# A Mamba-2 layer with a feed-forward block on eight cores: C of every group as one fp32 product, another order for dt's chain and the first scores, x in two transfers, no unread products

**Profiler page.** The page is one execution under the profiler, slowest core; times in us unless marked ns, Lnnn a source line. Parts: engine busy times, 40 slices in busy tenths (PEclk is TensorE's granted clock), DMA queues, the critical chain, the costliest instruction groups (busy, mean ns, idle before and its releaser), DMA issues.

```text
span 495.1 us, 6970 instructions; the slowest of 8 cores (490.1 to 495.1 us)
## 1 busy us (share of the span) xinstructions
PE 475.5 (96%) x2439; PEld 369.2 (75%) x2439; DVE 345.3 (70%) x547; ACT 316.0 (64%) x550; POOL 280.3 (57%) x173
## 2 busy tenths in 40 slices
PE   6899799999999999999999999999999999997995
PEld 2587587888888888877888888788878888763553
DVE  1599769757585758575856687487747766878842
ACT  2778569886977695779576977597776743331110
POOL 1456766894769486848666769658755463200000
PEclk9999999999999999999999999999999999997998
DMA  7566795588388748955798599947862631559200
GB/s 198 165 177 218 223 285 178 181 255 280 107 280 265 240 116 255 285 200 169 234 294 264 192 270 320 315 167 226 264 206 73 190 107 44 182 156 293 91 0 21
DMA packets 35602, 98.87 MB, mean 200 GB/s; under 512 B 3696, under 2 KB 10480, under 8 KB 34416
## 3 DMA queue, kind: packets, MB, share of 16 engines
q1 hardware_dynamic: 35424, 98.29, 63.3%
q10 hardware_dynamic: 144, 0.13, 0.1%
HBM read 98.08 MB, written 0.33 MB: 199 GB/s over the span
## 4 chain that ended last, share of the span: by engine, by line
PE 74%; issue 11%; DVE 8%; ACT 3%; DMA 2%; POOL 2%; SPq 0%; POOLq 0%; DVEq 0%
PE bank L84 15%; PE bank L86 14%; PE bank L85 14%; PE bank L1066 10%; PE bank L1034 8%; PE bank L997 5%; PE bank L1038 5%; DMA w_raw<-in_w_tiles 2%; DVE conv L581 2%; PE bank L1053 1%; POOL attn L887 1%; DVE attn L781 1%; POOL w_lo L859 1%; PE bank L986 1%; DVE attn L606 1%
## 5 line engine op out<-in xcount | busy, mean ns | idle before, releaser
L859 POOL TENSOR_TENSOR w_lo<-w_raw,w_hi 128x1024 fp32r<-128x1024 f32 x71 | 175.1, 2467 | 75.0 <-ACT w_hi L419 75.0
L581 DVE SCALAR_TENSOR_TENSOR conv<-bank,par,conv 128x511 f32<-128x511 f32 (+2 forms) x192 | 143.1, 746 | 6.7 <-ACT conv L424 2.2
L84 PE MATMUL bank<-x_hi,w_hi 128*128 128x512 f32 (+1 forms) x312 | 125.2, 401 | 3.7 <-DVE conv L581 2.1
L86 PE MATMUL bank<-x_hi,w_lo 128*128 128x512 f32 (+1 forms) x312 | 119.8, 384 | 0.0
L85 PE MATMUL bank<-x_lo,w_hi 128*128 128x512 f32 (+1 forms) x312 | 119.5, 383 | 0.0
L621 DVE TENSOR_TENSOR x_tok<-bank,w_tab 128x512 f32<-128x512 f32 x64 | 44.0, 687 | 83.6 <-PE bank L997 83.4
L424 ACT ACTIVATE conv<-bank,par 128x512 f32<-128x512 f32 x64 | 49.5, 774 | 79.9 <-PE bank L86 79.9
L419 ACT ACTIVATE w_hi<-w_raw 128x1024 fp32r<-128x1024 f32 x71 | 74.3, 1047 | 3.4 <-DMA w_raw<-in_w_tiles 3.4
L1034 PEld LDWEIGHTS bank<-x_tok,attn 128*128 128x128 f32 x384 | 52.7, 191 | 27.2 <-issue 25.4
L84 PEld LDWEIGHTS bank<-x_hi,w_hi 128*128 128x128 f32 x312 | 59.1, 189 | 14.1 <-POOL w_lo L859 3.1
L86 PEld LDWEIGHTS bank<-x_hi,w_lo 128*128 128x128 f32 x312 | 58.8, 188 | 12.3
(11 more groups left out here) (133 smaller groups left out, 626.7 us busy)
## 6 DMA issues: line engine op xcount, KB each, us to landing
w_raw<-in_w_tiles SPq DMA_DIRECT2D x72, 512.0 KB, 5.1
f_raw<-in_w_ffn SPq DMA_DIRECT2D x48, 448.0 KB, 5.4
wo_raw<-in_w_out SPq DMA_DIRECT2D x58, 256.0 KB, 5.1
attn<-cum_rows SPq DMA_DIRECT2D x8, 1024.0 KB, 8.3
w_early<-in_w_ffn SPq DMA_DIRECT2D x4, 896.0 KB, 9.9
attn<-in_w_ffn SPq DMA_DIRECT2D x4, 896.0 KB, 16.3
w_middle<-in_w_ffn SPq DMA_DIRECT2D x2, 896.0 KB, 7.6
x_tok<-in_w_ffn SPq DMA_DIRECT2D x2, 896.0 KB, 9.6
```

The source lines that it names most:

```text
L84: nc.tensor.matmul(dst, st_hi, mv_hi, start=first, stop=False)
L86: return nc.tensor.matmul(dst, st_lo, mv_hi, start=False, stop=last)
L581: return nc.vector.scalar_tensor_tensor(out=acc, in0=src[:, lo - d:lo - d + n], scalar=scale, in1=acc, op0=ALU.mult, op1=ALU.add)
L859: nc.gpsimd.tensor_tensor(w_lo[t % SPLIT][:, :], w_raw[t % RAW], w_hi[t % SPLIT][:, :].bitcast(F32), ALU.subtract).then_inc(w_lo_done, 1)
```

**Timings so far.**

| | us |
|---|---|
| median of 3 runs (lowest to highest) | 512.64 (496.52 to 513.1) |
| profiled execution, its own time | 496.88 |
| its span, slowest core | 495.1 |
| spans of the cores | 490.1 to 495.1 |
| busy: TensorE, VectorE, ScalarE, GpSimd | 475.5, 345.3, 316.0, 280.3 |
| granted TensorE clock, mean per core | 0.989 to 0.999 |

**Computes.**

```python
proj = einsum('bsd,ed->bse', x, in_proj_w)     # gate | hs, B, C | dt
hBC  = silu(causal_conv4(hBC) + conv_b)        # hs: 128 heads x 64; B, C: 8 groups x 128
dt   = clip(softplus(dt + dt_bias), 0, 100)
A_dt = dt * -exp(A_log); A_cum = cumsum(A_dt) within chunks of 128 tokens
# Y_diag: (C B^T) * exp(A_cum[l] - A_cum[s]), l >= s, times hs * dt
# Y_off : C times the states of the chunks before, times exp(A_cum)
g    = (Y_diag + Y_off + hs * D) * silu(gate)
out  = (g * rsqrt(mean over the group(g*g) + eps) * norm_w) @ out_proj_w.T
x    = layernorm(x + out)
# W = mean_w + mean(|w - mean_w|) * sign(w - mean_w) for w1, w2, w3
x    = layernorm(x + (silu(x @ W1.T) * (x @ W3.T)) @ W2.T)
```

**Patch.**

- C of a group: the C half of the weights comes by a transfer of its own into `wc`, is neither rounded nor split, and is multiplied as one fp32 product with `x_c`, an unrounded copy of the last 132 tokens of x that GpSimd makes. For the groups, ScalarE's w_hi and GpSimd's w_lo cover 512 columns, not 1024.
- dt: |dt + bias| is read straight from the product's bank; dt + bias itself is formed on VectorE beside it; exp(A_log) goes first, and the rounding of unit 1's weights stands behind Exp and Tanh. The small table of dt's parameters is loaded by ScalarE's queue.
- First scores: the clamp moves from VectorE (one operation over 2048 columns) to GpSimd (four over 512), in two steps of two quarters each; the weighting moves one step back, behind the table's copy; in that step ScalarE's Silu goes ahead of the decays, and its tap behind them.
- x arrives in two transfers (a quarter, then three quarters), and the first matmul of dt and the first rounding wait for the first only.
- The three products of constants at the start, which nobody reads, are left out.
- Near the end, the forming of feed-forward weights on VectorE is spread otherwise: 3 units ahead of the last sums (before 1), 1 behind them (4), 4 behind the variance (3).

```diff
+    wc = [sb(f"wc{i}", [P, HID]) for i in range(RAW)]
+    x_c = sb("x_c", [P, KD, CW])
     wo_raw = [sb(f"wo_raw{i}", [P, HID]) for i in range(WO)]
...
+    def cols_of(t):
+        return slice(0, HID if SEQ[t] < G else TILE)
...
             if t == RAW:
-                sp.wait_ge(pe_w, 1)
+                sp.wait_ge(pe_proj, 1)
             elif t > RAW:
                 sp.wait_ge(w_lo_done, t - RAW)
-            sp.dma_start(w_raw[t % RAW], w_tiles[SEQ[t]]).then_inc(ld_w[t % RAW], 16)
+            sp.dma_start(w_raw[t % RAW][:, cols_of(t)], w_tiles[SEQ[t]][:, cols_of(t)]).then_inc(ld_w[t % RAW], 16)
+            if SEQ[t] < G:
+                load_wc(SEQ[t])
...
+        def load_wc(gi):
+            if gi >= RAW:
+                sp.wait_ge(pe_w, SLOT[gi - RAW] + 1)
+            sp.dma_start(wc[gi % RAW][:, :], w_tiles[gi][:, HID:TILE]).then_inc(ld_wc[gi % RAW], 16)
...
         sp.dma_start(wdt_raw[:, :], w_dt).then_inc(ld_wdt, 16)
-        sp.dma_start(xs[:, :, :], xT).then_inc(ld_x, 16)
+        sp.dma_start(xs[:, 0, :], xT[:, 0, :]).then_inc(ld_x0, 16)
+        sp.dma_start(xs[:, 1:KD, :], xT[:, 1:KD, :]).then_inc(ld_x, 16)
         load_w(0)
         load_w(1)
-        sp.dma_start(dtp[:, :], dt_par).then_inc(ld_dtp, 16)
         load_w(2)
...
                 sp.wait_ge(x_lo_done, KD)
-                sp.wait_ge(pe_w, 1)
+                sp.wait_ge(pe_proj, 1)
+                sp.wait_ge(x_c_done, 1)
                 load_cum(0)
...
                 act.wait_ge(pe_w, t - SPLIT + 1)
-            nc.scalar.activation(w_hi[t % SPLIT][:, :], w_raw[t % RAW], ACT.Copy).then_inc(w_hi_done, 1)
+            at = cols_of(t)
+            nc.scalar.activation(w_hi[t % SPLIT][:, at], w_raw[t % RAW][:, at], ACT.Copy).then_inc(w_hi_done, 1)
...
                 nc.scalar.activation(scores[gi % 2], scores[gi % 2], ACT.Relu).then_inc(clamp_done, 1)
-            act.wait_ge(clamp_done, gi + 1)
+                act.wait_ge(clamp_done, gi)
+            else:
+                act.wait_ge(clamp0_done, HPG // 4)
             nc.scalar.activation(scores[gi % 2], scores[gi % 2], ACT.Exp, scale=-1.0).then_inc(exp_done, 1)
...
-        act.wait_ge(ld_x, 16)
+        nc.scalar.dma_start(dtp[:, :], dt_par).then_inc(ld_dtp, 16)
         for k in range(KD):
+            act.wait_ge(ld_x if k else ld_x0, 16)
             nc.scalar.activation(x_hi[:, k, :], xs[:, k, :], ACT.Copy).then_inc(x_hi_done, 1)
-        split_hi(1)
...
         act.wait_ge(ld_dtp, 16)
+        nc.scalar.activation(a_exp, dtp[:, 1:2], ACT.Exp).then_inc(a_exp_done, 1)
+        act.wait_ge(a_exp_done, 1)
+        nc.scalar.activation(a_neg, a_exp, ACT.Copy, scale=-1.0).then_inc(a_exp_done, 1)
         act.wait_ge(dt_mm, 1)
-        nc.scalar.activation(z[:, :], ps_dt[:, :], ACT.Identity, bias=dtp[:, 0:1]).then_inc(z_done, 1)
-        act.wait_ge(z_done, 1)
-        nc.scalar.activation(ab, z[:, :], ACT.Abs).then_inc(ab_done, 1)
+        nc.scalar.activation(ab, ps_dt[:, :], ACT.Abs, bias=dtp[:, 0:1]).then_inc(ab_done, 1)
         act.wait_ge(ab_done, 1)
...
         nc.scalar.activation(tanh_t[:, :], ab, ACT.Tanh, scale=0.5).then_inc(tanh_done, 1)
-        nc.scalar.activation(a_exp, dtp[:, 1:2], ACT.Exp).then_inc(a_exp_done, 1)
-        act.wait_ge(a_exp_done, 1)
-        nc.scalar.activation(a_neg, a_exp, ACT.Copy, scale=-1.0).then_inc(a_exp_done, 1)
+        split_hi(1)
         act.wait_ge(lost_done, 1)
...
         for i in range(STEPS):
-            if i == slot(0) + 1:
-                act.wait_ge(ld_par, 16)
-            if 1 <= i <= UNITS:
+            if 1 <= i <= UNITS and i != EXP_SLOTS[0] + 1:
                 tap3(i - 1)
-            if i == EXP_SLOTS[0]:
+            gi = group_of(i, 1)
+            if gi is not None:
+                c_tap3(gi)
...
+            burst = i == EXP_SLOTS[0]
+            if burst:
+                silu(i - 2)
+                c_silu(SEQ[i - 2])
                 decays()
...
                 nc.scalar.activation(ecum_t[:, :], cum_t[:, :], ACT.Exp).then_inc(ecum_done, 1)
-            gi = group_of(i, 1)
-            if gi is not None:
-                c_tap3(gi)
...
-            if i == EXP_SLOTS[0]:
                 split_hi(i + 2)
+                act.wait_ge(ld_par, 16)
+                tap3(i)
                 exp_scores(0)
...
                 gate(q)
-            if 2 <= i <= UNITS + 1:
+            if 2 <= i <= UNITS + 1 and not burst:
                 silu(i - 2)
             gi = group_of(i, 2)
-            if gi is not None:
+            if gi is not None and not burst:
                 c_silu(gi)
-            if i + 2 < UNITS and i != EXP_SLOTS[0]:
+            if i + 2 < UNITS and not burst:
                 split_hi(i + 2)
...
+        dve.wait_ge(ld_dtp, 16)
+        dve.wait_ge(ab_done, 1)
+        nc.vector.tensor_scalar(z[:, :], ps_dt[:, :], dtp[:, 0:1], None, ALU.add).then_inc(z_done, 1)
         dve.wait_ge(u_done, 1)
...
         dve.wait_ge(l1p_done, 1)
-        dve.wait_ge(share_done, 1)
+        dve.wait_ge(z_done, 1)
         nc.vector.scalar_tensor_tensor(out=dt_raw[:, :], in0=z[:, :], scalar=0.0, in1=lnw, op0=ALU.max, op1=ALU.add).then_inc(sp_done, 1)
...
                 scale_rows()
-                weigh_scores(0)
             if i == EXP_SLOTS[0] + 1:
...
                 dve.wait_ge(tab_done, 1)
-            if i == EXP_SLOTS[0] - 1:
-                dve.wait_ge(diff0_done, HPG // 4)
-                nc.vector.tensor_scalar(scores_flat[0], scores_flat[0], 0.0, None, ALU.max).then_inc(clamp_done, 1)
+                weigh_scores(0)
             gi = scores_at(i, -1)
...
         at = 2 * (HALF_STEP - 1 - FORM_FIRST)
-        form(range(at, at + 1))
+        form(range(at, at + 3))
         read_sums(PARTS - 1)
         gated(PARTS - 1)
-        form(range(at + 1, at + 5))
+        form(range(at + 3, at + 4))
         mean_square(G - 1)
...
         nc.vector.tensor_scalar(var, mv[:, 1:2], EPS, None, ALU.add).then_inc(ln_var, 1)
-        form(range(at + 5, at + 8))
+        form(range(at + 4, at + 8))
...
             pool.wait_ge(w_hi_done, t)
-            nc.gpsimd.tensor_tensor(w_lo[t % SPLIT][:, :], w_raw[t % RAW], w_hi[t % SPLIT][:, :].bitcast(F32),
+            at = cols_of(t)
+            nc.gpsimd.tensor_tensor(w_lo[t % SPLIT][:, at], w_raw[t % RAW][:, at], w_hi[t % SPLIT][:, at].bitcast(F32),
                                     ALU.subtract).then_inc(w_lo_done, 1)
...
             nc.gpsimd.tensor_tensor(at, own, at, ALU.subtract).then_inc(diff0_done, 1)
+            pool.wait_ge(diff0_done, k + 1)
+            nc.gpsimd.tensor_scalar(at, at, 0.0, None, ALU.max).then_inc(clamp0_done, 1)
...
         pool.sem_inc(const_done, 1)
+        pool.wait_ge(ld_x0, 16)
+        pool.wait_ge(ld_x, 16)
+        nc.gpsimd.tensor_copy(x_c[:, :, :], xs[:, :, OWN - HALO:S]).then_inc(x_c_done, 1)
         split_lo(1)
...
                 split_lo(i + 2)
-            if i == EXP_SLOTS[0] - 2:
-                for k in range(HPG // 4):
-                    first_diffs(k)
+            if i in (EXP_SLOTS[0] - 2, EXP_SLOTS[0] - 1):
+                for k in range(2):
+                    first_diffs(2 * (i - EXP_SLOTS[0] + 2) + k)
             if f_unit(i - 1) is not None:
...
             pe.wait_ge(ld_w[0], 16)
-            for half, dst, x in ((0, ps_proj_of(0)[:, :], xs), (1, ps_c_of(0)[:, 0:CW], xs[:, :, OWN - HALO:S])):
-                for k in range(KD):
-                    last = nc.tensor.matmul(dst, blk(w_raw[0], half, k), x[:, k, :], start=k == 0, stop=k == KD - 1)
-                last.then_inc((pe_proj, pe_w)[half], 1)
+            for k in range(KD):
+                last = nc.tensor.matmul(ps_proj_of(0)[:, :], blk(w_raw[0], 0, k), xs[:, k, :], start=k == 0, stop=k == KD - 1)
+            last.then_inc(pe_proj, 1)
...
                 pe.wait_ge(gT_done, quads_before(t, GT_LAG))
-            hi, lo = w_hi[t % SPLIT], w_lo[t % SPLIT]
+            if gi == 0:
+                pe.wait_ge(x_c_done, 1)
+            pe.wait_ge(ld_wc[gi % RAW], 16 * (gi // RAW + 1))
             for k in range(KD):
-                last = mm3(nc, ps_c_of(gi)[:, 0:CW], blk(hi, 1, k), blk(lo, 1, k), x_hi[:, k, OWN - HALO:S],
-                           x_lo[:, k, OWN - HALO:S], k == 0, k == KD - 1)
+                last = nc.tensor.matmul(ps_c_of(gi)[:, 0:CW], wc[gi % RAW][:, k * P:(k + 1) * P], x_c[:, k, :], start=k == 0,
+                                        stop=k == KD - 1)
             last.then_inc(pe_w, 1)
...
-        def unread(dst, n):
-            for _ in range(n):
-                nc.tensor.matmul(dst[:, :], mask[:, 0:P], mask[:, :], start=True, stop=True)
...
-        pe.wait_ge(const_done, 1)
-        unread(ps_gate, 3)
...
         pe.wait_ge(ld_wdt, 16)
-        pe.wait_ge(ld_x, 16)
         for k in range(KD):
+            pe.wait_ge(ld_x if k else ld_x0, 16)
             last = nc.tensor.matmul(ps_dt[:, :], wdt_raw[:, k * P:(k + 1) * P], xs[:, k, :], start=k == 0, stop=k == KD - 1)
...
```

(12 more changed lines are left out.)

**After the run.** Run time went up by 0.64%.

| | before | changed |
|---|---|---|
| median of 16 runs each, us (lowest to highest) | 497.62 (496.34 to 566.75) | 501.35 (496.96 to 567.65) |
| ratio, with its 95% interval | | 1.0064 (1.0036 to 1.0092) |
| profiled execution, its own time, us | 496.88 | 498.76 |
| spans of the cores, mean, us | 492.8 | 494.6 |
| busy: TensorE, VectorE, ScalarE, GpSimd, us | 475.5, 345.3, 316.0, 280.3 | 472.2, 342.8, 312.6, 276.4 |

The change makes the kernel slower by 0.64%, about 3 us, where 5 us less were forecast. The ratio rests on 10 runs of before and 12 of the changed kernel; the others, slowed by a lower granted clock, are left out. In 4 of these 12 the slowest two cores still had a mean clock of 0.978 to 0.983 and took 500.6 to 502.0 us. The other eight have a median of 498.3 us, 1.3 us above the 497.0 us of the ten of before.

The account below looks back on a forecast made before the run. TensorE was taken to set the time from 57.5 us, with VectorE full from 46 to 52 us. Terms 3.4 + 1.5 - 1 + 2 = 5.9 us, taken as 5 off 496.9 for overlap: 492 us, 80% range 486 to 508.

Parts of the forecast that it names:

- The clamp: First scores, 46 to 57.5 us: moving it from VectorE to GpSimd wins back most of 3.4 us, at most 4.0 us.
- the strongest way to the other side: First pairs: GpSimd delivers w_lo late, TensorE waits 3 us more and starts at the lower clock; 500 us, no chance given.
- dt's chain against the low clock: Start: dt's chain not behind unit 1's rounding wins 1 to 2 us; lower clock without unread products costs 1 us.
- C as one product: C's product, seven groups: one fp32 product saves 0.3 us each, about 2 us of TensorE, all where it is full.
- The end: Weights formed near the end of the kernel: counted as zero.

**Why the prediction was wrong.**

**The main cause.** The kernel became slower (ratio 1.0064, interval 1.0036 to 1.0092) because three parts of the change delay the stage before TensorE is full. The mark for this is VectorE's product with the token scales for the ninth pair of heads, "the ninth pair" below: it starts at 104.1 us and not at 99.5 us, in the mean of the cores. The three parts are the clamps of the first scores on GpSimd, the missing unread products, and the transfers issued just ahead of the store of the running sum. With all three undone, and all the rest of the change kept, the ninth pair starts at 99.9 us and the kernel takes 0.9953 of the time before (0.9942 to 0.9964). Undone one by one they give back 1.6, 2.1 and 1.1 us of the ninth pair's 4.6 us (0.5, 1.8 and 0.8 us by the median of the cores), together 4.2 us (3.1 us). Two traces of the same code differ by 0.9 us at this mark, so that the three together and the unread products are shown, while the shares of the clamps and of the store are uncertain. This is the cause of the 1.8 us by which the mean span of the cores grew in the traces; about half of the measured 0.64% comes besides from four runs in which two cores had a lower mean clock, which stays open (below).

**The clamp: the step that failed, in its sign.** The prediction counted the clamp's 3.4 us on VectorE, the busiest engine of the stretch, as won, and let GpSimd pay for the clamps with the halved w_lo of groups 1 to 4. These take 1.29 us and not 2.35 us each, 4.2 us less in all, but they are done before the broadcast load lands. What stands behind the clamps on GpSimd are w_lo of units 6 and 7, whole ones. The clamps cost GpSimd 1.5 us each, 6.0 us in all, against 3.41 us in one piece on VectorE, of which only about 1.1 us was VectorE's own work (an estimate: on every core its end lay 1.08 to 1.09 us behind that of the w_lo that had started just before it). The differences between the clamps take another 4.2 us; GpSimd is busy without a pause from 37.8 to 52.8 us on the slowest core. w_lo of unit 7 ended at 51.1 us, 7.1 us later than before, in the mean of the cores, and VectorE, rid of its clamp, was busy for only 4.28 of the 6 us from 46 to 52 us. With the clamp back on VectorE w_lo ended 4.0 us earlier, but only 1.6 us of this reached the ninth pair (0.5 us by the median), for VectorE then became the one waited for. So the move won nothing of the 3.4 us, and by these traces lost a little. The prediction had named this as the strongest way to the other side: w_lo late, TensorE waiting 3 us more and at the lower clock, 500 us. It came about in kind and nearly in size, with 3.0 us more idle time and 1.1 us more at the low clock before the ninth pair, though the clamps are only one of its three causes. With only the clamps, the differences' two steps and the later weighting put into the kernel before, the ninth pair came 7.1 us late, and there ScalarE's exp, in its old place ahead of a Silu, waited 7.0 us for the clamps, and TensorE 5.5 us for that Silu. The full change puts that Silu ahead of the exp, which the prediction did not price; it may keep most of this loss away, but this reordering was not run by itself, so its share is not shown.

**dt's chain against the low clock: mis-sized.** The prediction gave the new order of dt's chain 1 to 2 us and charged 1 us for leaving out the three unread products. With these products put back, the running sum was done at 22.4 us against 23.5 us before, so the order gives about 1.1 us (two traces of the same code differ by 0.4 us here). Without them, passes of the dt product took 0.92 us and not 0.46 us, it ended 2.0 us later than before (14.9 against 12.9 us), and the running sum at 24.2 us, 0.8 us later than before. With the products put back the ninth pair came 2.1 us earlier: they were worth twice the 1 us charged. What was missed beside the size is the second reader of the delay: TensorE's own products stand behind the dt product in order, so its first product in three parts (hi*hi, hi*lo, lo*hi) started 1.9 us later (19.0 against 17.1 us). By the Trainium skill ("TensorE: Matmul & The Clock Gate", section "What's actually happening") the throttled state is the default one and activity releases it; the two runs that differ in these products alone agree, with 5.49 and 2.84 us for the same six passes on core 4.

**The store: not in the prediction.** The transfer of C's weights apart from B's puts one more wait into SyncE's queue, and the weights of unit 5 came free behind it, within 1 us of the store of 64 KB. The store then took 4.6 us and not 2.8, in the mean of the cores, and the broadcast load behind it landed 2.6 us later than before (35.5 against 33.0 us). The weights of unit 7 landed 4.7 us later (43.5 against 38.8 us), though issued only 0.5 us later. With unit 5's weights issued behind the store it took 1.9 us, the broadcast landed 1.4 us earlier and the ninth pair started 1.1 us earlier (0.8 us by the median). With all three parts undone unit 7's weights still landed at 41.0 us, so a part of their delay is not the store's, and its cause stays open. In the kernel before and in the changed one the store landed 0.2 us after unit 5's weights (medians of the cores, 26.1 and 25.9 us; 28.9 and 28.7 us). The Trainium skill ("DMA: Bandwidth & Descriptors", section "Queues, rings and completion order") has each DMA engine take its descriptors in ring order, and the trace agrees with this order.

**C as one product: right in size, small in worth.** The prediction took 0.3 us for the C product of each of seven groups, 2 us in all, and put all of it where TensorE is full. But four of these groups lie ahead of that stage. TensorE's work up to the ninth pair fell from 76.1 to 74.7 us, 1.4 us for the four groups in it, so some 0.35 us each; the three groups behind gave 0.35 us together, not 0.9: the stretch from the ninth pair to the last sums went from 339.4 to 339.05 us on every core. The halved rounding and w_lo made ScalarE and GpSimd less busy (312.6 against 316.0 us, 276.4 against 280.3 us), without a gain that a mark shows. Even in the kernel with the three parts undone, with 2.1 us less work, the ninth pair did not start earlier than before (99.9 against 99.5 us): idle time (6.5 against 5.4 us) and the low clock (2.1 against 0.9 us) took it. TensorE's longest waits there are for VectorE.

**The end: counted as zero, worth 1.2 us.** Two formings of weights moved into VectorE's wait for the last sums, and three fewer behind them, took the stretch from these sums to the first mean from 7.6 to 6.4 us. Alone on the kernel before, this order gave the same 6.4 us, and its two shortest times lay 0.8 us below that kernel's median. Beside it TensorE fell to the low clock near 450 us on two cores and not on seven. The part behind the first mean took 42.2 us on every core that did not fall, and in the mean 42.6 us against 43.8 us before. In the six traces with the new order 19 of 48 cores fell, so that some of these 1.2 us may be the order's doing and some chance. Then 4.6 - 0.4 - 1.2 - 1.2 = 1.8 us, which is what the mean span grew by.

What stays open: four of the changed kernel's twelve runs in the ratio had two cores with a mean clock of 0.978 to 0.983, which is worth some 5 us to these runs and is about half of the 0.64%. No run here shows whether the change makes them more frequent; the kernel before, on another chip, had six cores at 0.973 to 0.978 in its run of 503.7 us.

**What to carry to other kernels.**

Before work is moved from a full engine to one with slack, look at what stands behind its new place in that engine's order, and at what releases it: slack averaged over a stretch is not slack between two operations that others wait for. An operation on another engine is priced by rows of that engine, not by those of the engine it leaves; and a long row beside a busy neighbour may be mostly a wait, as the clamp's was, which its end against the neighbour's shows. A transfer that becomes free earlier or is cut in two can end up just ahead of a small store that a chain waits for; read the queue's order around such a store, and the work that keeps TensorE busy ahead of its first product, as parts of the change.

**What the runs showed of the hardware.**

- GpSimd's clamp of 128 x 512 fp32 values by one constant took 1.48 to 1.50 us on most cores (1.6 us in four of 32), longer than its difference of two tensors of that size (1.03 to 1.09 us in most). VectorE clamped four times as many in 3.35 to 3.42 us, most of which was a wait for GpSimd.
- Passes at half speed ahead of TensorE's first products do not show in the clock column. The stretch from 9 to 16 us on core 4, changed kernel and the one with the unread products back, in this order:

```profile
9.00:16.00 7.00, 5.84 (x7) 2.52 (x8) 1.89 (x3) 2.28 (x6) 0.62 (x1) 1.00 0.82 266
```

```profile
9.00:16.00 7.00, 6.32 (x16) 2.73 (x15) 4.57 (x8) 4.87 (x10) 1.11 (x2) 1.00 0.64 215
```

  The clock column says 1.00 in both, with 7 matmul instructions in one and 16 in the other. The trace's records of the granted clock begin only at 15.92 us on this core in the changed kernel and at 8.44 us with the products back, and the column counts the time without a record as 1.00. On core 3 of the changed kernel they begin at 11.56 us, and there the passes' spacing falls from 0.85 to 0.43 us. So durations have to be read there.
- Where a w_lo on GpSimd and a clamp or weighting on VectorE overlapped, the one that started second ended a fixed time after the first had ended, whenever it had started. VectorE's clamp ended 1.08 to 1.09 us after the w_lo that it had started behind (32 cores of four kernels); the weighting, 2.29 us where it started alone, ended 2.15 us after the w_lo in most and took up to 3.68 us. A w_lo that started during a clamp or a weighting ended 2.2 to 2.3 us after it, took up to 4.4 us, and 2.35 us alone. A w_lo that had started first took 2.34 to 2.42 us, as if alone. Core 0 with the clamp back on VectorE:

```profile
40.99 2.35 POOL L883 TENSOR_TENSOR w_lo<-w_raw,w_hi 128x1024 fp32r<-128x1024 f32 x1
41.07 3.35 DVE L804 TENSOR_SCALAR attn<-attn 128x2048 f32<-128x2048 f32 x1 [1.95 <-POOL attn L911]
```

  The Trainium skill ("Trainium Architecture — The Big Picture", section "What this means for kernel authors") says that these two engines share a port pair, held by one of them at a time as an exclusive lock; the trace agrees, as the second one's end follows the first one's and the first one is not slowed.
- In the trace of the kernel with the clamp back, two cores were granted a clock of 0.81 for the last 36 us, where all eight cores do products for the feed-forward block. Core 3:

```profile
461.00:497.00 36.00, 34.76 (x90) 18.07 (x88) 17.89 (x33) 3.97 (x7) 0.00 (x0) 0.81 0.07 28
```

  That core took 500.7 us and core 2, with the same 0.81, 499.4 us; the other six took 490.9 to 495.7 us. With the unread products back, cores 0 and 1 had 0.81 from 461 to 485 us, and the other six 1.00. The Trainium skill ("TensorE: Matmul & The Clock Gate", section "Seeing it yourself") states a peak-current limit that takes a whole die to 13/16 of the clock; 0.81 agrees with 13/16, but here two cores of a die had it and the other two did not, and the measurement decides.
